# Pacing the table gathers of a recommendation tower by its lookups and grams, with one layer-2 product moved behind the last gram

**Profile.** The page is one execution under the profiler, slowest core; times in us unless marked ns, Lnnn a source line. Parts: engine busy times, 40 slices in busy tenths (PEclk is TensorE's granted clock), DMA queues, the critical chain, the costliest instruction groups (busy, mean ns, idle before and its releaser), DMA issues.

```text
span 141.9 us, 2512 instructions
## 1 busy us (share of the span) xinstructions
PE 105.2 (74%) x980; PEld 85.6 (60%) x980; DVE 73.1 (52%) x161; ACT 61.4 (43%) x146; POOL 64.3 (45%) x69
## 2 busy tenths in 40 slices
PE   6999969179000004958999996679989998989693
PEld 2378848166000004726888884468979997989581
DVE  2599992430001603019999995059970527117610
ACT  3565580140001107019669505368931828217441
POOL 4678777777777777508587785600000000000000
PEclk9999999987755555586899999999999999999999
DMA  3988997517221222431589921100000000000000
GB/s 77 327 333 236 181 358 249 198 40 244 87 54 39 55 55 55 122 137 38 149 202 354 355 77 43 50 23 0 5 0 5 0 5 0 0 2 5 0 5 1
DMA packets 6494, 14.78 MB, mean 104 GB/s; under 512 B 1681, under 2 KB 2193, under 8 KB 6482
## 3 DMA queue, kind: packets, MB, share of 16 engines
q1 hardware_dynamic: 4418, 10.62, 23.2%
q0 software_dynamic: 1920, 3.94, 10.0%
q10 hardware_dynamic: 144, 0.05, 0.3%
HBM read 14.61 MB, written 0.00 MB: 103 GB/s over the span
## 4 chain that ended last, share of the span: by engine, by line
PE 43%; another core or an unknown queue 19%; issue 16%; ACT 15%; DVE 6%; ACTq 0%; DVEq 0%
PE gram_ps L555 9%; PE gram_ps L518 6%; PE mlp_ps L584 6%; PE gram_ps L523 5%; PE turn_ps L506 5%; DVE z_sb L265 5%; ACT upper_sb L407 4%; ACT embT L423 4%; PE mlp_ps L624 4%; PE turn_ps L536 2%; ACT embT L252 2%; PE mlp_ps L560 2%; PE mlp_ps L632 2%; ACT ids_bc L392 2%
## 5 line engine op out<-in xcount | busy, mean ns | idle before, releaser
L378 POOL DMA_INDIRECT emb<-in_tbl_dram,ids_sb x60 | 62.9, 1048 | 26.8 <-issue 17.1
L478 DVE TENSOR_SCALAR hot<-ids_bc,row_f 125x1024 fp32r<-125x1024 int32 x43 | 29.9, 754 | 24.0 <-issue 14.8
L518 PE MATMUL mlp_ps<-hot,upper_sb 125*128 125x512 f32 x26 | 8.9, 498 | 23.4 <-ACT upper_sb L407 19.8
L265 DVE COPY z_sb<-gram_ps 32x128 f32<-32x128 f32 (+1 forms) x64 | 17.0, 266 | 16.2 <-PE gram_ps L555 15.3
L252 ACT COPY embT<-turn_ps 128x512 f32<-128x512 f32 (+2 forms) x18 | 10.3, 592 | 25.3 <-remote 20.7
L518 PEld LDWEIGHTS mlp_ps<-hot,upper_sb 125*128 125x128 f32 x26 | 5.9, 236 | 25.3 <-ACT upper_sb L407 20.3
L265 ACT COPY z_sb<-gram_ps 32x128 f32<-32x128 f32 (+1 forms) x64 | 15.6, 244 | 12.2 <-PE gram_ps L555 11.5
L423 ACT COPY embT<-gram_ps 128x1024 f32<-128x1024 f32 (+1 forms) x7 | 8.4, 1207 | 24.8 <-issue 15.5
L483 DVE TENSOR_TENSOR lower_sb<-tbl_sb,upper_sb 125x1024 fp32r<-125x1024 f32 (+2 forms) x13 | 13.7, 1067 | 10.2 <-ACT upper_sb L407 10.2
L518 PE MATMUL gram_ps<-hot,upper_sb 125*128 125x512 f32 x64 | 18.1, 429 | 1.0 <-ACT upper_sb L407 1.0
L555 PE MATMUL gram_ps<-embT 128*64 128x56 f32 x512 | 16.9, 223 | 2.4 <-issue 1.8
(11 more groups left out here) (50 smaller groups left out, 80.2 us busy)
## 6 DMA issues: line engine op xcount, KB each, us to landing
tbl_sb<-in_hot_tables_dram SPq DMA_DIRECT2D x9, 512.0 KB
ids_bc<-in_ids_t_dram SPq DMA_DIRECT2D x11, 256.0 KB
emb<-in_tbl_dram,ids_sb POOLq DMA_INDIRECT x60, 2.5
w1p_sb<-in_w_pairs_dram SPq DMA_DIRECT2D x1, 768.0 KB
tbl_sb<-in_hot_tables_dram SPq DMA_DIRECT2D x1, 640.0 KB
tbl_sb<-in_hot_tables_dram SPq DMA_DIRECT2D x2, 256.0 KB
w_sb<-in_W_top_dram SPq DMA_DIRECT2D x1, 512.0 KB
bot_sb<-in_bottom_t_dram SPq DMA_DIRECT2D x1, 256.0 KB
```

The source lines that it names most:

```text
L265: last = copy(dst.rearrange("p w b (k q) -> p w b k q", k=2), own)
L378: pool.indirect_dma_start(emb[:, t % 2, s, :], None, tbls[f], bass.IndirectOffsetOnAxis(ids_sb[:, t, f:f + 1], 0))\
L478: nc.vector.tensor_scalar(hot[0:OP, b, r:r + 2, :], ids_bc[0:OP, a, :, :], rows[0:OP, r:r + 1], None, ALU.is_equal).then_inc(hot_ready, 2)
L518: nc.tensor.matmul(bank, upper_sb[0:OP, b, r, :], hot[0:OP, b, r, :], start=(r == 0), stop=False)
```

**Old kernel.**

- time, median of 3 runs: 146.57 us (144.37 to 147.11)
- the profiled execution's own time: 143.75 us
- its span: 141.9 us
- TensorE's granted clock, mean: 0.892 of full speed
- busy: PE, DVE, ACT, POOL: 105.2, 73.1, 61.4, 64.3 us
- chain of work that ended last: PE 43%, "another core or an unknown queue" 19%, "issue" 16%, ACT 15%, DVE 6%

**Task.**

```python
e = stack([tbl_f[ids[:, f]] for f in range(26)], axis=1)        # 512 x 26 x 128
all_emb = concatenate([bottom[:, None, :], e], axis=1)          # 512 x 27 x 128
gram = einsum('bfd,bgd->bfg', all_emb, all_emb)
z = gram[:, triu_i, triu_j]                                     # 512 x 351
h = concatenate([z, bottom], axis=1)
h = maximum(h @ W_top1 + b_top1, 0.0)                           # 512
h = maximum(h @ W_top2 + b_top2, 0.0)                           # 256
return h @ W_top3                                               # 1
```

**Patch.** POOL waits at fifteen gathers more. A gather g = 5 + 3n, for n = 1 to 11 (g = 8, 11, 14, ... 38), waits until `hot_done` is n, that is until lookup n - 1 is finished. Gathers 45, 48, 51 and 57 wait until `gram_done` is 1, 3, 4 and 5: the first half gram of tile 0, the first and the second of tile 1, the first of tile 2. In `steps()`, piece 0 of layer 2 of tile 2 moves from ahead of the two half grams of tile 3 to behind their merge and the bottom products ("rest"), so that both pieces stand there together.

```diff
+PACE_HOT = {5 + 3 * n: n for n in range(1, NO + 1)}
+PACE_GRAM = {45: 1, 48: 3, 51: 4, 57: 5}
...
-    out += [l1[2][0], turn[3][3], l1[2][1], turn[3][4], ("bottom", 3), l2[2][0]]
-    return out + [*gram[3], merge[3], ("rest", T - 1), l2[2][1], ("last", T - 1), l3[2], *l2[3], l3[3]]
+    out += [l1[2][0], turn[3][3], l1[2][1], turn[3][4], ("bottom", 3)]
+    return out + [*gram[3], merge[3], ("rest", T - 1), *l2[2], ("last", T - 1), l3[2], *l2[3], l3[3]]
...
                     for s in range(s0, s1):
                         f = GATHER[s]
+                        if t * NG + s in PACE_HOT:
+                            pool.wait_ge(hot_done, PACE_HOT[t * NG + s])
+                        if t * NG + s in PACE_GRAM:
+                            pool.wait_ge(gram_done, PACE_GRAM[t * NG + s])
                         pool.indirect_dma_start(emb[:, t % 2, s, :], None, tbls[f],
```

**After the run.** The edit saved 11.0% of the run time.

The kernel after takes **128.44 us** (127.76 to 129.31), the kernel before 145.66 (144.37 to 147.11): a ratio of 0.890, with a 95% interval from 0.881 to 0.899. The ratio compares the fast runs of the two kernels alone; two of the four runs of the kernel before were slow ones and lift its median, and without them the gain is 16 us. The profiled execution took 127.9 us with a span of 126.1. The forecast was 120 us, in a range from 108 to 143.

The account below looks back on a forecast made before the run. The prediction took PE's counts, held while POOL issues gathers without a break, to bound the kernel. From the profiled 143.75 us: - 27.6 (lookups) - 1.2 (layer 2) + 5.0 (gathers beside grams) = 120 us, range 108 to 143.

Parts of the forecast that it names:

- What bounds the kernel: At ACT's 42.6 us of waits: PE's counts, once held, stay held while POOL issues gathers without a break.
- rival 2: Holds move into the grams beside gathers 38 to 44 and later: 20 us instead of 5, 135 us; chance 0.15.
- The waits for lookups: From gather 17 on, breaks in POOL's gathers free lookup counts, so lookup 10 starts 27.6 us sooner, at 54.6.
- as such cost nothing: Claim that the added waits delay nothing: three gathers take 3.75 us, less than a lookup's 4.0, so POOL keeps pace.
- Layer 2 of tile 2: Piece 0 moved from ahead of tile 3's grams lets them start 1.2 us sooner; worth 0.1 to 1.2 us.
- Gathers beside grams: Gathers 38 to 59 now run after lookup 10, beside the grams: 5 us more, at most 11.4, at least nothing.
- The 0.6 us for each gather: Price of a late gather, from PE standing three times, 1.8 us in all, inside the first half grams.
- the share of 0.45: Part of the late gathers' 27.5 us in which half grams fall, 12 us; it set the cost at 5 us.
- The four waits for half grams bind little here: Claim that gather 45 is due 8.75 us after lookup 10, with the 2.0 us first half gram close behind that lookup.
- a hold broken after at most three gathers: The main forecast's case, 120 us with its own range of 109 to 131; chance 0.62.
- Rival 1: The holds have a cause other than the gathers, so the waits are idle: 142.5 us; chance 0.13.
- Rival 3: Breaks free nothing quickly; POOL and PE stop each other in turn, costing 49 us: 164 us; chance 0.10.

**Why the prediction was right, and where its sum was not.**

**What bounds the kernel** was read rightly: counts that come late, and POOL's breaks that free them. The forecast time was 8 us too low, within its own range (109 to 131). Of its signs, ACT's waits (13.1 us for about 12), POOL's wait at gather 17 (2.59 us), lookup 10 (54.26 for 55) and the grams of tile 3 came. The clock did not stay at its upper level past the lookups (0.73 in the crawl), and a hold of over 5 us beside the grams, the sign of rival 2, came too.

**The waits for lookups**, -27.6 us: measured -28.0. The count of lookup 3 was to be seen between 28.3 and 31.9, taken as 30.1; ACT acted on it at 30.57. That the sum then came out so close is luck, as two steps missed and cancelled: lookup 4 did not end as before, so that lookup 5 started at 32.61 and not at 34.6; and the five lookups from there took 21.65 us and not 20.0, mainly because some counts still came 2 to 3 us late (lookup 6 ended at 40.78, and gather 26 and DVE's masks for lookup 8 were let go at 44.11 and 44.05; lookup 8 took 5.0 us). The granted clock of 1.00 in the lookups came as said. That the waits "as such cost nothing" held there: PE is busy for 19.55 of 20 us.

**Layer 2 of tile 2**, -1.2 us: from the end of ACT's last copy to the grams of tile 3 it is 0.05 us instead of 1.27, and layer 1 of the last tile waits 0.47 instead of 1.36. The upper of its two values held, by the timelines; no run's time resolves it. (The 124.93 in the prediction's subtraction stands in no row; from 124.89, the end of ACT's copy, it is 1.27 us.)

**Gathers beside grams**, +5.0 us: this is the term that failed. With the other two as measured, 127.9 = 143.75 - 28.0 - 1.2 + 13.4, so it was 13.4 us by what is left over, above its upper bound of 11.4. Two choices made it small. The 0.6 us for each gather came from the last gathers of all, beside which PE stood three times, and the runs show 1.45 for the first seven of the late ones and 0.43 for the others, 0.76 as a mean. And the share of 0.45, for the time in which half grams run, took it that gathers cost nothing beside the other steps; the changed order, which moved them there, was slower. The sentence on the four waits, "The four waits for half grams bind little here", passed over what stands ahead of the first of them, and so did the forecast's "a hold broken after at most three gathers", where rival 2 itself counts seven: gathers 35 to 44 are ten in a row, as the wait at gather 38 is for a lookup that has ended. Of the 13.4 us, 10 lie in the first two half grams (16 against 6.4 us), and some 2 of these are the lower clock behind the crawl, which the sum had no term for. The gathers then ran to 99.1 us instead of the forecast's 88, since each of the four waits was for a half gram that came late.

**Rival 1**, holds that are not the gathers', is out: plain loads in their place take 39 us off the kernel before. The Trainium skill's rule weighed there, that no DMA contends with a compute engine ("SBUF — State Buffer", "Who interferes with whom"), agrees with the plain loads by SP and by POOL, which cost nothing. The gathers, which are DMAs too, go against it as it is worded: the late ones cost 16.7 us here, and the measurement decides. Whether that is contention for something is not shown; moved bytes it is not. The rival's argument, that gathers alone do not start a hold, stands all the same: from 74.2 to 78.2 us of the kernel before lookups kept full pace beside gathers 1.25 us apart. (That stretch begins 3.5 us after the end of a pause of POOL's at 70.69, so it shows that a hold need not come at once, not that a longer run is harmless.)

**Rival 2**, holds that move into the grams, has the mechanism of what was lost, at 13.4 us instead of its 20. The time cannot part it from the forecast: 128.44 us lies in the ranges of both (109 to 131, and 128 to 143). By the sign that the prediction itself set, a hold of over 5 us beside the grams, it did come, with the crawl from 61.8 to 71.8 us; the forecast's range held the time because the lookups' term came out as large as said, and because the three stretches behind the first wait cost some 3 us and not rival 2's 11. Without the waits for half grams rival 2 is all there is (143.46 us). **Rival 3** did not come: the four waits for half grams were over in 1.7 to 3.6 us each.

**Open.** What in an indirect gather holds PE's counts back, and at times PE's next instruction, no run shows: not whether it is the ids, the scattered rows or the longer making of descriptors, nor by what way it reaches PE. Nor is it shown what starts a hold: with the same unbroken gathers, it was there 4 us into the run in the kernels with quick lookups, and 15 us into it with one wait. Spacing was shown on seven late gathers, in one run; the kernel with all 22 spaced, and with something for POOL to do that leaves DVE's ports alone, was not run. Iota and the wait for it came together there, so which of the two makes the spacing harmless is not told apart.

**What to carry to other kernels.**

When an engine's finished work is acted on late, with no releaser in the profile, look at what POOL does just then and whether the late ones are let go in its breaks. A wait that breaks a run of indirect gathers is worth what it frees only if the work behind it is not met by the next run: the same eleven waits gained nothing alone; with four more among the later gathers, and 1.2 us from layer 2, the kernel gained 16 us. Do not price such gathers at so much each: seven cost 10.2 us at 1.25 us apart and 4.4 at 2.0 us apart, the iotas between them included. Nor count on every further break: one that split the run of ten only moved the crawl.

**What was not expected of the hardware.**

- Indirect gathers of 128 rows of 512 bytes held up PE and those that wait for its counts; plain loads of the same bytes did not, issued by SP or by POOL: 22 gathers cost 16.7 us, 22 plain loads in their place nothing that shows (0.3 us more and 0.7 less). POOL took 0.54 us for one of ten plain loads in a row and 0.94 for a gather.
- Gathers 1.25 us apart stretched two half grams from 4.3 us to 16; gathers 2.0 us apart, with POOL busy in between, to 4.5.
- In such a hold PE issues one to five matmuls every 0.7 to 2.8 us with no wait in the profile, for 30 us in the longest, and its granted clock falls to a mean of 0.56 there and 0.73 in the kernel after. Behind the latter, 79 matmuls take 4.75 us at a clock of 0.50 instead of 2.54.
